# A fused attention and expert layer: first load split, fills moved to GpSimd, fewer idle products, and the wait for the last sends moved from GpSimd to SyncE

**Profiler page.** The page is one execution under the profiler, slowest core; times in us unless marked ns, Lnnn a source line. Parts: engine busy times, 40 slices in busy tenths (PEclk is TensorE's granted clock), DMA queues, the critical chain, the costliest instruction groups (busy, mean ns, idle before and its releaser), DMA issues.

```text
span 338.5 us, 7392 instructions
## 1 busy us (share of the span) xinstructions
PE 286.6 (85%) x2248; PEld 254.3 (75%) x2248; DVE 277.7 (82%) x1073; ACT 163.3 (48%) x361; POOL 208.2 (61%) x228
## 2 busy tenths in 40 slices
PE   2989999999999998989789999999999999991000
PEld 2768697878787887846569999999999999991000
DVE  7999998989898989899896877777776767797365
ACT  1475366656566656524235565555555565540000
POOL 3000077677777777777777775777777777777100
PEclk9999999999999999999999999999999999997555
DMA  6789999931212121200331212233332333448997
GB/s 179 227 305 416 357 416 411 377 121 60 78 47 74 45 71 39 64 29 23 87 90 32 65 44 60 88 95 108 90 100 90 104 96 100 165 156 287 370 364 287
DMA packets 32551, 52.61 MB, mean 155 GB/s; under 512 B 5303, under 2 KB 23831, under 8 KB 30721
## 3 DMA queue, kind: packets, MB, share of 16 engines
q1 hardware_dynamic: 24416, 37.24, 32.6%
q0 software_dynamic: 6656, 10.72, 9.6%
q10 hardware_dynamic: 1440, 4.19, 3.1%
HBM read 22.95 MB, written 33.16 MB: 166 GB/s over the span
## 4 chain that ended last, share of the span: by engine, by line
DVE 38%; PE 24%; DMA 13%; issue 12%; POOL 7%; ACT 3%; SPq 1%; POOLq 0%; DVEq 0%
PE bank L788 16%; DMA shares<-yo,row_tokens 10%; POOL shares L529 7%; DVE stats L1132 4%; DMA pair_late<-shares 3%; DVE xs L1129 3%; DVE w_lo L1275 3%; DVE top_idx L1158 3%; DVE on L1120 2%; DVE rnrm L1115 2%; DVE top_val L1153 2%; DVE phiqt L1086 2%; DVE phik L1080 2%; PE bank L796 1%; PE bank L830 1%
## 5 line engine op out<-in xcount | busy, mean ns | idle before, releaser
L509 POOL DMA_INDIRECT places<-xs,spot x128 | 126.4, 987 | 78.9 <-issue 77.4
L529 POOL DMA_INDIRECT shares<-yo,row_tokens x80 | 78.5, 982 | 26.7 <-issue 17.5
L1424 DVE SCALAR_TENSOR_TENSOR hid_lo<-bank,hid_hi 128x512 fp32r<-128x512 f32 x80 | 55.1, 691 | 17.6 <-ACT hid_hi L998 16.2
L998 ACT ACTIVATE hid_hi<-bank 128x512 fp32r<-128x512 f32 x80 | 47.9, 599 | 19.5 <-PE bank L788 14.6
L788 PE MATMUL bank<-hid_hi,w_hi 128*128 128x256 f32 x160 | 48.5, 303 | 0.5 <-DVE hid_lo L1424 0.5
L788 PE MATMUL bank<-rt_hi,w_hi 128*128 128x256 f32 x160 | 48.4, 303 | 0.5 <-DVE rt_lo L1275 0.5
L788 PE MATMUL bank<-rt_lo,w_hi 128*128 128x256 f32 x160 | 45.2, 283 | 0.0
L788 PE MATMUL bank<-rt_hi,w_lo 128*128 128x256 f32 x160 | 45.2, 282 | 0.0
L788 PE MATMUL bank<-hid_lo,w_hi 128*128 128x256 f32 x160 | 45.1, 282 | 0.0
L788 PE MATMUL bank<-hid_hi,w_lo 128*128 128x256 f32 x160 | 45.1, 282 | 0.0
L1005 ACT COPY yt<-bank 128x256 f32<-128x256 f32 x40 | 14.9, 373 | 43.5 <-PE bank L788 43.5
(11 more groups left out here) (173 smaller groups left out, 643.4 us busy)
## 6 DMA issues: line engine op xcount, KB each, us to landing
shares<-zeros SPq DMA_DIRECT2D x8, 1024.0 KB, 17.5
places<-empty SPq DMA_DIRECT2D x8, 720.0 KB, 9.1
rows<-places SPq DMA_DIRECT2D x40, 144.0 KB, 2.1
xs<-in_L_attn_x_dram SPq DMA_DIRECT2D x8, 512.0 KB, 4.7
pair_early<-shares SPq DMA_DIRECT2D x4, 1024.0 KB, 5.4
w<-n_L_ffn_experts_out_dram SPq DMA_DIRECT2D x8, 256.0 KB, 4.1
w<-L_ffn_experts_inter_dram SPq DMA_DIRECT2D x8, 256.0 KB, 5.2
places<-xs,spot POOLq DMA_INDIRECT x128, 2.4
```

The lines of the kernel that those rows point to most:

```text
L509: g.indirect_dma_start(out=places, out_offset=bass.IndirectOffsetOnAxis(ap=spot[:, b.n, k, t:t + 1], axis=0), in_=xs[:, b.n, t, :], in_off ...
L529: g.indirect_dma_start(out=shares, out_offset=bass.IndirectOffsetOnAxis(ap=row_tokens[:, c % KEPT, k:k + 1], axis=0), in_=yo[:, c % KEPT, ...
L998: f(hid_hl[0][:, v, 2 * h:2 * h + 2, :].rearrange("p i n -> p (i n)"), bank[2 + 2 * v + h][:], ACT.Relu).then_inc(h_hi_ready, 1)
L1424: v.scalar_tensor_tensor(out=lo, in0=bank[2 + 2 * w + h][:], scalar=0.0, in1=hi.bitcast(F32), op0=ALU.max, op1=ALU.subtract).then_inc(h_lo ...
```

**Old kernel.**

| | us |
|---|---|
| median of 3 runs | 339.95 (339.75 to 342.38) |
| the profiled execution, its own time | 340.63 |
| its span in the trace | 338.5 |
| mean granted TensorE clock | 0.956 of full speed |
| busy: PE, DVE, ACT, POOL | 286.6, 277.7, 163.3, 208.2 |

**Reference program.**

```python
x = L0_attn_x                                   # (8, 1024, 128) float32
x = x + linear_attention(layernorm(x), w_qkv, w_out)
x = x + experts(layernorm(x), W_router, b_router, experts_inter, experts_out)

# linear_attention: 16 heads of 8; q = elu(q)+1, k = elu(k)+1
kv  = einsum('bhsd,bhse->bhde', k, v)
out = einsum('bhsd,bhde->bhse', q, kv) / max(q . sum_s(k), 1e-6)
# experts: 8 experts, the best 2 per token, capacity 1280 rows per expert (T = 8192 tokens)
order = argsort(-routing_mask, axis=0, stable=True)[:capacity]
hmid  = relu(einsum('ceh,ehi->cei', rows, experts_inter))
out   = einsum('cei,eih->ceh', hmid, experts_out) * weight
combined = zeros.at[token].add(out)
```

**Change tried.**

- **First load.** x(0) is loaded in two halves of four tiles each; the first counts on a new semaphore `x_first`, the second on `x_in[0]`. VectorE's statistics of the first four tiles wait for the first half alone.
- **Fills.** The memsets of `empty` and `zeros` go from the start of VectorE's program to GpSimd, behind its constants.
- **Idle products.** `HEAD_WARM` goes from (14, 8) to (10, 4).
- **The last sends.** `arrived(NB - 1)` is gone. The last sequence's sends count on `sent[0]`, which sequence 0 used before, so 256 counts mean sequence 0 and 512 mean both. `needs` is capped at 7; a second tensor `need_last` (in a free piece of `stats`) holds 256 or 512 for each chunk, and SyncE reads it too and waits for `sent[0]`. `find_needs` computes it with two more instructions. GpSimd waits for `sent[0]` at 512 at its very end.

```diff
-HEAD_WARM = (14, 8)
+HEAD_WARM = (10, 4)
...
+    FULL = TILES * TOP * 16
...
-        sent = [sem(f"sent{b}") for b in range(NB)]
+        sent = [sem(f"sent{b}") for b in range(NB - 1)]
...
+        need_last = stats[:, 0].rearrange("p a b -> p (a b)")[:, 0:CHUNKS].bitcast(I32)
...
-            load_x(Seq.fixed(0))
+            sp.dma_start(xs[:, 0, 0:HALF, 0:D], x_v[0][:, 0:HALF]).then_inc(x_first, ON_QUEUE)
+            sp.dma_start(xs[:, 0, HALF:TILES, 0:D], x_v[0][:, HALF:TILES]).then_inc(x_in[0], ON_QUEUE)
...
-                sp.wait_ge(landed, sp.value_load(needs[0:1, m, e:e + 1], min_val=1, max_val=NB))
+                early = sp.value_load(needs[0:1, m, e:e + 1], min_val=1, max_val=NB - 1)
+                latest = sp.value_load(need_last[0:1, c:c + 1], min_val=FULL, max_val=2 * FULL)
+                sp.wait_ge(landed, early)
+                sp.wait_ge(sent[0], latest)
...
+            g.memset(empty[:], 0.0).then_inc(empty_set, 1)
+            pool.wait_ge(empty_set, 1)
+            g.memset(empty[:, :, D + E:PAY].bitcast(I32), ROWS).then_inc(empty_set, 1)
+            g.memset(zeros[:], 0.0).then_inc(zeros_set, 1)
...
-                            oob_is_err=False).then_inc(sent[b.n], ON_QUEUE)
+                            oob_is_err=False).then_inc(sent[b.n % (NB - 1)], ON_QUEUE)
...
-            arrived(NB - 1)
...
+            pool.wait_ge(sent[0], 2 * FULL)
...
-            v.memset(empty[:], 0.0).then_inc(empty_set, 1)
-            dve.wait_ge(empty_set, 1)
-            v.memset(empty[:, :, D + E:PAY].bitcast(I32), ROWS).then_inc(empty_set, 1)
-            v.memset(zeros[:], 0.0).then_inc(zeros_set, 1)
...
-                    dve.wait_ge(x_in[s.u], (s.half + 1) * ON_QUEUE)
+                    if s.n == 0:
+                        dve.wait_ge(x_first, ON_QUEUE)
+                    else:
+                        dve.wait_ge(x_in[s.u], (s.half + 1) * ON_QUEUE)
                     for k in range(TILES):
+                        if s.n == 0 and k == HALF:
+                            dve.wait_ge(x_in[0], ON_QUEUE)
...
-                v.tensor_scalar(needs[:], late[:], 1.0, None, ALU.add).then_inc(needs_set, 1)
+                v.tensor_scalar(needs[:], late[:], 1.0, float(NB - 1), ALU.add, ALU.min)
+                v.tensor_scalar(late[:], late[:], float(NB - 2), float(3 - NB), ALU.max, ALU.add).then_inc(needs_chain, 1)
+                dve.wait_ge(needs_chain, 3)
+                v.tensor_scalar(need_last, late[:].rearrange("p m e -> p (m e)"), float(FULL), None,
+                                ALU.mult).then_inc(needs_set, 1)
```

More of the change, by code:

```diff
@@ L257, in moe_layer @@
         const_z, const_done, payload_ids = sem("const_z"), sem("const_done"), sem("payload_ids")
+        x_first = sem("x_first")
         empty_set, empty_stored = sem("empty_set"), sem("empty_stored")
@@ L447, in _ @@
                    allow_small_or_imprecise_dtypes=True).then_inc(limits_set, 1)
+            g.memset(empty[:], 0.0).then_inc(empty_set, 1)
+            pool.wait_ge(empty_set, 1)
+            g.memset(empty[:, :, D + E:PAY].bitcast(I32), ROWS).then_inc(empty_set, 1)
+            g.memset(zeros[:], 0.0).then_inc(zeros_set, 1)
             def arrived(b):
-                pool.wait_ge(sent[b], TILES * TOP * ON_QUEUE)
+                pool.wait_ge(sent[b], FULL)
                 pool.sem_inc(landed, 1)
```

**Forecast.** The prediction took GpSimd as the bound from 64.84 us to its last scatter, with the head setting its start. Terms -2.1 + 0.3 - 0.7 = -2.5 us took the median from 339.95 to 337.4, range 336.0 to 339.6.

**After the run.** Run time went down by 0.76%.

Measured beside each other, 20 runs of each kernel: 338.25 us median after (336.35 to 339.93) against 341.53 before (337.91 to 343.83). The ratio is 0.9924, 95% interval 0.9898 to 0.9949. On the 339.95 us of the runs shown first that is 337.4. The two profiled executions took 340.63 and 337.01 us, with spans of 338.5 and 335.0.

The account below looks back on a forecast made before the run.

Parts of the forecast that it names:

- The hole, -2.1: GpSimd between last send and first scatter: the 2.40 us gap shrinks to 0.30, all 80 scatters 2.1 us earlier.
- The loss to `yo`, +0.3: GpSimd's scatters near chunk 37: level with `yo`, part two delayed by `find_needs`; 0.3 us lost, at most 1.
- SyncE's second read, 0: SyncE's added register load per chunk, some 0.45 us: chunk 1's rows 0.6 late but covered, cost 0.
- The cover named: TensorE at start of part two: idle products and chunk 0's products hide chunk 1's late rows; without it 0.6 us.
- The head, 0.9 - 0.2 = -0.7: Start of the kernel: `lift` and statistics 0.9 us earlier, weights 0.2 later; gain 0.7, bounds 0.2 and 1.3.
- the weights' landing: Head loads: weights queue behind one more issue of x, landing 0.2 us later, bounds 0 and 0.6.
- The path in the head: TensorE and VectorE after `lift`: both 0.9 us earlier, with four idle transposes 0.227 apart at the low clock.
- The fills, 0: Fills of `empty` and `zeros` on GpSimd: done by 16.5 us even at triple time, before SyncE's 18.50; covered.
- A rule that was weighed: Shared GpSimd and VectorE port: the `zeros` fill could hold a VectorE variance step until near 7.6; same or 0.2 us worse.
- The sum: Whole kernel: -2.1 + 0.3 - 0.7 = -2.5 us; profiled execution 340.63 to 338.1, median 339.95 to 337.4.
- the end takes it back: Rival at the tail: full DMA engines queue earlier loads, or `yo` comes later; price 1.2, 338.6 us, chance 0.15.
- the clock turns it to the other side: Rival in the head: fewer idle products keep TensorE's clock low, costing 4.3 us; 341.75 us, chance 0.05.

Follow-up runs that it names:

- the sends alone: Kernel before with only the last sends' wait moved from `arrived(NB - 1)` to `sent[0]`; 338.27 us, ratio 0.9914.
- the head alone: Changed kernel with the last sends' wait put back, keeping x(0) in two loads, fills on GpSimd and idle products (10, 4); 339.12 us, ratio 0.9942.
- the changed kernel with the reduction: Changed kernel with one idle VectorE reduction of about 1.1 us put ahead of `find_needs`; 339.2 us, ratio 0.9953 to the kernel before.
- the one with one register read: Changed kernel without the second register read on SyncE and its wait for the first eight chunks; 338.21 us, one run.
- with fewer idle products: Changed kernel with 5 idle products instead of 12 ahead of the first product of the part by chunks; 336.90 us, ratio 0.9886.
- the kernel before with the reduction: Kernel before with one idle VectorE reduction of about 1.1 us put ahead of `find_needs`; 339.99 us, ratio 0.9978.

**Why the prediction was right.**

- **The hole, -2.1.** Measured -2.09, and by the mechanism named: one semaphore, `sent[7]`, although the trace named `yo`. With the sends alone the hole closes too, and it comes back with the head alone.
- **The loss to `yo`, +0.3.** The step said that GpSimd would come level with `yo` at chunk 37, and a gap above 0.30 stands there: 0.85, with 0.70 ahead of it. Their loss, 0.95, is three times the term and just inside its bound of 1. But the loss of the whole stretch is +0.27, since the kernel before lost 0.66 at its last scatter but one and the changed one only 0.30 in a longer call; why is not shown. The prediction had the earlier trace rows with the 0.48 and the 1.45 in it and never priced them. The term is right only as a difference. What it was built on, a part two that is 0.3 later, is right for `find_needs` itself (0.31 on VectorE) and too small for part two: from the start of the sends, `yo` of chunk 39 is 1.23 later in the changed kernel than with the head alone, which differs in the sends only. TensorE's longer idle time and the fall of the clock behind it make most of that.
- **SyncE's second read, 0.** The rows of chunk 1 were late by about the 0.6 worked out. The cover named, TensorE's idle products, is none: these stand behind the late turns in TensorE's order and are pushed out with them. This is the step that was wrong in kind. Its price stayed small for a reason that the prediction did not have: behind the idle products TensorE had waited 0.4 to 0.5 for `rt_lo` (0.51 before, 0.42 with the head alone), and the late turns use up that wait.
- **The head, 0.9 - 0.2 = -0.7.** The 0.9 stands: from the landing of the weights to VectorE's block of 16 statistics it is 6.53 us before and 5.71 in the changed kernel with the reduction (`lift` 1.49 in both, so all at the low level), 0.82 less; where the clock rose within `lift` (0.97 and 0.98), 5.99 with the sends alone and 5.11 in the changed kernel, 0.88 less. The term that was mis-sized is the weights' landing, taken as 0.2 later: it is 0.59 earlier over fourteen profiles. Two halves are issued in 0.47 + 0.49 us against 0.72 for the whole, so the router's weight is issued 0.15 later and not 0.6, and the issue of the first half is done 0.25 sooner than that of the whole. That the earlier first bytes bring the landing forward is likely, not shown. The start of the sends moved by 1.65 in this pair: 0.22 by the landing, 0.9 by the step above, and 0.5 because `lift` took 0.98 and not 1.49, the rise of TensorE's pace having come earlier in this one execution. Over the profiles it is 1.2 (old head 64.38, 64.84, 65.37; new head 62.88 to 64.83, mean 63.63 of eight), against 0.7 forecast.
- **The path in the head.** The prediction let both paths out of `lift` move by 0.9 and the four idle transposes run 0.227 apart. They took 0.64 together, the pace of the high level (1.09 in one of eight profiles only). So TensorE's path moved by 1.24, counted from the weights' landing to the first transposes of x (5.29 in the changed kernel against 6.53 with the sends alone). VectorE's path, over its copy `w_t`, now ends last, and it is the one that moved by 0.9. Ahead of `lift` the ten idle transposes do end last, as forecast: `w_kept` was there at 8.60 and `lift` starts at 9.38. The sum came right by VectorE's path.
- **The fills, 0.** Ended at 7.25, long before 18.50. A rule that was weighed came true. In the Trainium skill, SBUF — State Buffer, section SBUF: two separate sides, GpSimd and some forms of VectorE's work exclude each other for whole instructions; the trace agrees, also in which forms: two-input steps beside the fill took their usual 0.18, the TENSOR_SCALAR 1.03. The turned weights were ready at 7.27, when the TENSOR_SCALAR ended at 7.28, so it cost nothing, within the 0 to 0.2 forecast.
- **The sum.** Forecast -2.5 against the profiled execution: it came out at -3.62. The 1.1 between them are 0.42 of the landing, 0.5 of the pace in `lift`, 0.37 of the sends' own stretch and 0.12 around the span, less 0.34 in the tail. The timed ratio gives -2.6 on 339.95. That the number fits is partly luck. Alone, the sends gave -2.9 where the terms say -2.1 + 0.3 = -1.8, and the head gave -2.0 where they say -0.7; both intervals (-1.9 to -3.9 and -0.85 to -3.1, on 339.95) leave the forecast term just out. Together the two gave -2.6. The profiled pairs of the parts show less, 1.7 and 1.2 of span, and where the rest comes from is open; the kernel before scatters over 5.9 us (337.91 to 343.83), with mean clocks of 0.952 to 0.962 in the 35 runs beside the parts.
- **Rivals.** That the end takes it back is true in part: the last scatter starts 3.84 earlier and the span is 3.5 shorter. That the clock turns it to the other side did not happen in the profiled head. It happened in part in one of the eight profiles with the new head, the one with one register read, whose sends started 1.6 later than the changed kernel's. (The price of that rival was taken too low: its 4.56 us of products leave out the 0.86 of L581 that stands between them on the same chain, 5.42 in all.) And it happened in a place that no rival named, the start of part two, for about 0.5 us at `yo` of chunk 39.

**What to carry to other kernels.**

When a wait is removed from the engine that sets the pace, list what it will meet next in the same table as the gain: here the data of another engine at one place, and at another a stretched call of its own, and the two don't add. Idle work put in to keep a clock up covers nothing that stands ahead of it on the same engine; count it as path as soon as its predecessor is late. A short instruction added on one engine can lengthen the idle time of another; look at what clock that one has afterwards. And a load that is split in two need not delay what is queued behind it: here it came earlier, so price the start of the first bytes beside the issues.

**What was not expected of the hardware.**

- **TensorE's clock fell in ten of fourteen profiles** at the start of part two, for about 3.5 us, after the same 14 idle products and 1.90 us or more without work, and stayed at 2.4 GHz in four, after 1.48 to 1.90. Each kernel has one profile, and with 1.90 both outcomes occur. In the head the rise moves as well: `lift` took 0.98 in one profile and 1.49 in another with the same head. In the Trainium skill, TensorE: Matmul & The Clock Gate, section Part 1: The HAM clock gate (the "warmup" mystery), the point of the rise differs from run to run of one kernel; the profiles of the head agree.
- **A fill on GpSimd is as fast as on VectorE**: 1.81 us for 128x2048 against 1.76. I had allowed for three times as much.
- **A register read from memory on SyncE** takes 0.27 us in part two and 1.16 in the tail, where the DMA engines are full.
- **A scatter of GpSimd lengthens** near the end: at the last but one it took 1.45 us for 0.97 in the kernel before, 1.64 with the sends alone and 1.53 with fewer idle products, each with a longer gap ahead of it. With the head alone one of 1.95 stands two before the last, and 1.83 three before the last in the kernel before with the reduction, both behind an ordinary gap. What holds it was not tried.
